# A fused decoder with masked attention: two rounding operations of the expert weights done by GpSimd instead of VectorE, with a second buffer

**Profile.** The page is one execution under the profiler, slowest core; times in us unless marked ns, Lnnn a source line. Parts: engine busy times, 40 slices in busy tenths (PEclk is TensorE's granted clock), DMA queues, the critical chain, the costliest instruction groups (busy, mean ns, idle before and its releaser), DMA issues. The chain is left out here.

```text
span 2068.0 us, 29847 instructions
## 1 busy us (share of the span) xinstructions
PE 1658.9 (80%) x8274; PEld 1095.3 (53%) x8294; DVE 1223.0 (59%) x2787; ACT 892.3 (43%) x2810; POOL 689.4 (33%) x662
## 2 busy tenths in 40 slices
PE   4877778665455478878999999999998777999965
PEld 3555533342232256645666666666665654777743
DVE  2888679769796645545666656666565231323255
ACT  3666600142251177745455554555445211333311
POOL 0333266214225501134344343443433065000174
PEclk9999989666686699989999999999999788999987
DMA  3111800010122100210000000000010432333332
GB/s 102 42 38 51 322 18 0 0 37 30 46 87 72 46 13 13 87 38 6 9 8 5 5 5 8 8 5 5 5 49 0 154 97 96 104 104 104 93 104 85
DMA packets 68347, 108.56 MB, mean 52 GB/s; under 512 B 9819, under 2 KB 55515, under 8 KB 67547
## 3 DMA queue, kind: packets, MB, share of 16 engines
q1 hardware_dynamic: 58563, 83.26, 12.0%
q0 software_dynamic: 8704, 23.08, 3.6%
q10 hardware_dynamic: 1008, 1.31, 0.2%
HBM read 60.04 MB, written 41.29 MB: 49 GB/s over the span
## 5 line engine op out<-in xcount | busy, mean ns | idle before, releaser
L1609 ACT ACTIVATE x_prob<-x_s,x_nb,x_rs 128x256 f32<-128x256 f32 x256 | 142.7, 563 | 183.3 <-DVE x_nb L1718 182.9
L507 ACT ACTIVATE a_prob<-a_ps_s,a_nmax 128x128 f32<-128x128 f32 x512 | 181.4, 401 | 17.5 <-DVE a_nmax L598 17.5
L2218 POOL DMA_INDIRECT m_got<-moe_out,m_slot_u x64 | 61.8, 966 | 236.9 <-DMA moe_out<-m_ysb 210.7
L1776 POOL TENSOR_TENSOR xT<-x_own,x_other 128x512 f32<-128x512 f32 x64 | 81.1, 1267 | 161.2 <-DVE x_other L1661 136.1
L1519 PE MATMUL x_s<-x_kT,x_qT 128*128 128x256 f32 x512 | 134.3, 386 | 0.0
L1537 PE MATMUL x_o<-x_pT,x_v 128*128 128x512 f32 x256 | 123.5, 605 | 6.3 <-ACT x_pT L1617 6.3
L1468 PE MATMUL x_F<-w_x_wq,x_xT 128*128 128x512 f32 x256 | 121.9, 599 | 7.1 <-ACT x_kT L1600 7.1
L507 ACT ACTIVATION_READ_ACCUMULATOR a_prob<-a_ps_s,a_nmax 128x1 f32 x512 | 122.9, 240 | 0.0
L1943 PE MATMUL m_bank<-mxq,xT 128*128 128x352 f32 x256 | 97.3, 511 | 31.4 <-DVE m_hs L2136 30.9
L1545 PE MATMUL x_p<-w_x_wo,xT 128*128 128x256 f32 x512 | 113.2, 379 | 0.0
L2150 DVE TENSOR_TENSOR m_h<-m_bank,m_sl 128x176 f32<-128x176 f32 x79 | 27.0, 341 | 142.6 <-ACT m_sl L2096 142.6
(11 more groups left out here) (321 smaller groups left out, 4094.4 us busy)
## 6 DMA issues: line engine op xcount, KB each, us to landing
moe_in<-zero SPq DMA_DIRECT2D x20, 512.0 KB, 14.4
m_xs<-moe_in SPq DMA_DIRECT2D x79, 128.0 KB, 2.1
moe_out<-m_ysb SPq DMA_DIRECT2D x79, 128.0 KB, 1.7
a_wv<-in_L_ffn_mxw SPq DMA_DIRECT2D x12, 512.0 KB, 3.7
w_ex_gu<-in_L_ffn_expert_gu SPq DMA_DIRECT2D x1, 5632.0 KB
mx_out<-mx_ysb SPq DMA_DIRECT2D x10, 512.0 KB, 3.2
a_xs<-X SPq DMA_DIRECT2D x32, 128.0 KB, 3.1
w_ex_down<-in_L_ffn_expert_down SPq DMA_DIRECT2D x1, 2816.0 KB
```

The lines of the kernel that those rows point to most:

```text
L507: m = nc.scalar.activation(prob[:, h, :], ps_s[:, bank, at, :], ACT.Exp, bias=nmax[:, bank, at:at + 1], accum_out=sums[u][:, h:h + 1])
L1609: m = nc.scalar.activation(prob[i % 2][:, e, :], ps_s[i % 2][:, e, :], ACT.Exp, bias=nb[:, h:h + 1], scale=rs[u][:, h:h + 1], accum_out=su ...
L1776: nc.gpsimd.tensor_tensor(qr[:, j], own[j % 2][:], other[j % 2][:], ALU.add).then_inc(S["q_ready"], 1)
```

**Starting point.**

- time, median of 3 runs: 2072.57 us (2071.29 to 2075.77)
- the profiled execution: 2069.81 us, span 2068.0 us
- busy in the span: TensorE (PE), VectorE (DVE), ScalarE (ACT), GpSimd (POOL): 1658.9, 1223.0, 892.3, 689.4 us
- granted TensorE clock, mean of the span: 0.898 of full speed
- busy from 130 to 176 us (46.00 us): PE, DVE, ACT, POOL: 37.07, 38.12, 28.28, 14.84 us
- granted TensorE clock in that stretch: 0.85
- GpSimd's rstd operation in the attention stages (L692), mean: 0.55 us
- VectorE's wait for it, from 54.8 to 221.9 us: 12.0 us, 11 times

**Task.**

```python
x = _layernorm(x + _L0_attn_ref(x, ...))      # x is (16, 128, 256); 16 heads, causal
...
def mxfp8_qdq(x):                              # blocks of 32 share a power-of-two scale
    xb = x.reshape(shp[:-1] + (shp[-1] // BLOCK, BLOCK))
    amax = jnp.max(jnp.abs(xb), axis=-1, keepdims=True)
    exp = jnp.floor(jnp.log2(jnp.where(amax > 0, amax, 1.0)))
    scale = jnp.exp2(jnp.clip(exp - E4M3_MAX_POW2, -127.0, 127.0))
    q = jnp.clip(xb / scale, -E4M3_MAX, E4M3_MAX).astype(jnp.float8_e4m3fn)
    return (q.astype(x.dtype) * scale).reshape(shp)
...
w13q = mxfp8_qdq(w13)                          # (8, 512, 256)
w2q = mxfp8_qdq(w2)                            # (8, 256, 256)
```

**Change tried.** The addition and the subtraction of the rounding go from VectorE to GpSimd. VectorE's `mx_round` now ends with the powers of two, in one of two buffers `wm`. GpSimd adds them at the end of the period, after rstd; it subtracts them and scales the block back in the next period, ahead of the next block's first scaling. VectorE rounds block i only when block i - 2 has been subtracted, and it no longer waits for the end of its own block.

```diff
--- before.py
+++ after.py
@@ -255,9 +255,7 @@
 
     nc.vector.tensor_scalar(m.bitcast(I32), v.bitcast(I32), EXPONENT, None, ALU.bitwise_and)
     link(nc.vector.tensor_scalar(v, v, 448.0, -448.0, ALU.min, ALU.max))
-    link(nc.vector.tensor_scalar(m, m, 2.0 ** -6, ROUND, ALU.max, ALU.mult))
-    link(nc.vector.tensor_tensor(v, v, m, ALU.add))
-    return nc.vector.tensor_tensor(v, v, m, ALU.subtract)
+    return nc.vector.tensor_scalar(m, m, 2.0 ** -6, ROUND, ALU.max, ALU.mult)
 
 
 WG, WROWS, BL = 12, 4, 32
@@ -319,11 +317,11 @@
             mx_dram, mxq = mxw
             NBL = WROWS * D // BL
             wv = [sb(f"wv{u}", [P, NBL, BL]) for u in range(2)]
-            wm, wamax = sb("wm", [P, NBL, BL]), sb("wamax", [P, NBL])
+            wm, wamax = [sb(f"wm{u}", [P, NBL, BL]) for u in range(2)], sb("wamax", [P, NBL])
             wscale, winv = ([sb(f"{n}{u}", [P, NBL]) for u in range(2)] for n in ("wscale", "winv"))
             wv_in = [sem(f"wv_in{u}") for u in range(2)]
-            winv_ready, wscaled, wrounded, wq_ready, dmx = (
-                sem("winv_ready"), sem("wscaled"), sem("wrounded"), sem("wq_ready"), sem("dve_mx"))
+            winv_ready, wscaled, wmagic, wadded, wrounded, wq_ready, dmx = (
+                sem("winv_ready"), sem("wscaled"), sem("wmagic"), sem("wadded"), sem("wrounded"), sem("wq_ready"), sem("dve_mx"))
 
         with nc.Block() as block:
             @block.sync
@@ -627,7 +625,7 @@
                     cb.end()
 
                 if mxw:
-                    cw = Chain(dve, dmx, 6)
+                    cw = Chain(dve, dmx, 4)
 
                 def weight_scales(i, u):
                     cw.start(i)
@@ -636,8 +634,8 @@
 
                 def weights_rounded(i, u):
                     dve.wait_ge(wscaled, i + 1)
-                    mx_round(nc, cw.link, wv[u][:], wm[:]).then_inc(wrounded, 1)
-                    dve.wait_ge(wrounded, i + 1)
+                    dve.wait_ge(wrounded, count(i - 1))
+                    mx_round(nc, cw.link, wv[u][:], wm[u][:]).then_inc(wmagic, 1)
                     cw.end()
 
                 def period(k, u, has):
@@ -675,7 +673,13 @@
                     pool.wait_ge(winv_ready, i + 1)
                     nc.gpsimd.tensor_tensor(wv[u][:], wv[u][:], bcast(winv[u][:, :], BL), ALU.mult).then_inc(wscaled, 1)
 
+                def weights_added(i, u):
+                    pool.wait_ge(wmagic, i + 1)
+                    nc.gpsimd.tensor_tensor(wv[u][:], wv[u][:], wm[u][:], ALU.add).then_inc(wadded, 1)
+
                 def weights_out(i, u):
+                    pool.wait_ge(wadded, i + 1)
+                    nc.gpsimd.tensor_tensor(wv[u][:], wv[u][:], wm[u][:], ALU.subtract).then_inc(wrounded, 1)
                     pool.wait_ge(wrounded, i + 1)
                     nc.gpsimd.tensor_tensor(mxq[:, bass.ds(i, 1), :].rearrange("p a (n k) -> p (a n) k", k=BL), wv[u][:],
                                             bcast(wscale[u][:, :], BL), ALU.mult).then_inc(wq_ready, 1)
@@ -684,12 +688,15 @@
                     quantise = mxw and (not isinstance(k, int) or 2 <= k < NB - 2)
                     if has(-1):
                         spread_reciprocals(k - 1)
+                    if mxw and (not isinstance(k, int) or 3 <= k < NB - 1):
+                        weights_out(k - 3, 1 - u)
                     if quantise:
                         weights_scaled(k - 2, u)
-                        weights_out(k - 2, u)
                     if has(-1):
                         pool.wait_ge(ve_ready, k)
                         nc.gpsimd.tensor_tensor(rstd[:, 0:1], ve[:, 0:1], g["mhalf"][:, 0:1], ALU.pow).then_inc(rstd_ready, 1)
+                    if quantise:
+                        weights_added(k - 2, u)
 
                 periods(pool, period, *span)
```

**Outcome.** About level: a run takes 0.15% more time than it did.

The changed kernel takes 2077.45 us (median of 20 runs, 2074.72 to 2078.96), the kernel before 2074.85 us (20 runs, 2069.80 to 2078.73) beside it. The ratio is 1.0015, with a 95% interval of 1.0009 to 1.0021: slower by about 3 us, which is 0.15%, where 18 us less had been forecast.

A forecast was written before the change was run, and what follows sets the result against it. VectorE bounded the weight-quantising stretch at 15.19 us a tile; a GpSimd-VectorE loop of 13.65 us would replace it. Twelve tiles gaining 1.54 us each give 18 us, so 2054.5 us, range 2046 to 2062 us.

The forecast's parts named there:

- VectorE bounds the time of one row tile: Where the twelve weight blocks are quantised, VectorE was taken as the bound, one row tile taking 15.19 us before the change.
- the two operations off its list free 2.45 us of it: Moving addition and subtraction off VectorE saves 2.45 us a tile, plus a wait of about 0.5 us before rstd.
- GpSimd's list becomes a loop with VectorE and sets the tile, 13.65 us: GpSimd's 9.68 us from rstd to first scaling, VectorE's 2.05 and 1.41 us, and handoffs set each weight-block tile.
- The row loads, requested later, land about when TensorE wants them: Row loads wait for a block leaving one tile later, yet arrive about on time; TensorE has some microseconds of slack.
- The cost of GpSimd's addition and subtraction, 2.35 us each: Each operation moved to GpSimd takes 2.35 us, like its only operation on two full 128x1024 tensors.
- the sum of the loop: Per weight-block tile: 9.68 us of GpSimd, 2.05 and 1.41 us of VectorE, some 0.5 us handoffs, 13.65 us in all.
- The way named for a slower end: VectorE's work on the same memory stretches GpSimd's two new operations to 4 us each: loop 17 us, kernel about 2094; slower 0.07.

**Why the prediction was wrong.**

The main cause: two VectorE operations that the change does not touch do not run beside GpSimd's long operations but end only with them, and the change puts GpSimd's work beside both. The operation that normalises each tile went from 0.41 to 2.44 us, as it waits out GpSimd's new addition; the first operation on the scales of each weight block went from 0.18 to 1.79 us in the median, as it waits out GpSimd's last multiplication, which moved to that place. Together they put 42 us on VectorE, more than the 29.4 us that the change takes off it. With the normalisation replaced by reductions that copy, a form that does not wait, and all else as in the changed kernel, the time was 2052.7 us, 0.9914 of the kernel before (0.9896 to 0.9931). That kernel leaves out the normalisation in the first stage; in the kernel before, the same replacement and that of the scale operations saved nothing (2074.3 us against 2071.6). With the order changed so that GpSimd's addition no longer meets the normalisation, and nothing left out, the ratio was 0.9947 (0.9930 to 0.9963).

Point by point:

- VectorE bounds the time of one row tile, and the two operations off its list free 2.45 us of it: right as far as the runs show. With the normalisation in the form that does not wait, the tile fell from 15.19 to 13.27 us.
- GpSimd's list becomes a loop with VectorE and sets the tile, 13.65 us: right, once nothing is held. With the normalisation replaced the tile was 13.27 us, with the scale operations replaced as well 13.45 us, and that last kernel took 2053.5 us against 2071.6 us before, 18 us less, as forecast.
- The row loads, requested later, land about when TensorE wants them: right to within little. In that last kernel TensorE waited for them five times between 54.8 and 200 us of its span, 2.3 us in all.
- The cost of GpSimd's addition and subtraction, 2.35 us each from the one operation with two full operands: right, 2.36 us.
- The step that failed: the sum of the loop. It took every VectorE operation at its duration of before, as if it ran freely beside GpSimd, and allowed 0.5 us for all handoffs. In the changed kernel, the normalisation ends with GpSimd's addition. What VectorE does next, the write of the normalised tile and the reciprocal of the softmax sums, can only then follow, and GpSimd's spread waits for it: 3.37 us pass from the start of the addition to that of the spread, against 2.32 us with the normalisation replaced. In the same way the last scale step and the reciprocal of the scale can only follow the multiplication, so 2.63 us pass from its start to that of the next block's scaling, against 1.87. That is 1.05 and 0.76 us; with 0.4 us in which the residual sum came late for TensorE's output, it is the whole difference between 13.2 and 15.4 us, the lengths of one tile with the normalisation replaced and of one in the changed kernel.
- The way named for a slower end was a meeting of the two engines, but with its wrong side: GpSimd's two new operations were to stretch to 4 us each. They kept 2.36 us, and VectorE's were held. That the kernel did end slower is not this rival come true: its price, 2094 us, had another mechanism, and the meeting that did happen had no price at all.

The Trainium skill has the rule: in "SBUF — State Buffer", section "Who interferes with whom", VectorE's second pair of ports is GpSimd's own, a tensor-with-scalar operation can take both, and whichever of the two engines starts first holds the pair for its whole instruction. This case's trace agrees: the normalising operation starts 0.07 us behind the addition and ends 0.15 us behind its end. The same section of the Trainium skill says that a reduction never contends. The trace agrees: the one of 1.21 us did not stretch beside the subtraction. The Trainium skill's "VectorE: DVE Perf Modes", section "Mode 2×_2P", wants the outermost counts of input and output both even or equal for the mode that takes both ports. The run in which the scale operation had counts of 36 and 3 agrees, with 0.19 us against 1.79.

The trace of the kernel before had a sign of it, in the convolution stage, where GpSimd multiplies beside VectorE. This view of line L830 gives the minimum, median and maximum of one operation on 128x128:

```profile
L830 DVE SCALAR_TENSOR_TENSOR conv_toep<-w_conv_anti,w_conv_d,w_conv_toep x16: 329/524/2391, 267.8 to 372.7; 128x128 f32<-128x128 f32 x16
```

An engine's operation of one shape that varies sevenfold, up to the duration of a GpSimd operation (2.3 us there), is worth asking about before work is moved to GpSimd. The timeline of that stage bears it out:

```profile
302.83 4.56 POOL L738 TENSOR_TENSOR conv_kv<-w_conv_ctxT 128x1024 f32 x2 [1.39 <-PE conv_y L764]
302.91 2.35 DVE L830 SCALAR_TENSOR_TENSOR conv_toep<-w_conv_anti,w_conv_d,w_conv_toep 128x128 f32<-128x128 f32 x1
...
311.07 0.34 DVE L830 SCALAR_TENSOR_TENSOR conv_toep<-w_conv_anti,w_conv_d,w_conv_toep 128x128 f32<-128x128 f32 x1
```

The eight long ones of the sixteen, 0.70 us and more, all start during a GpSimd multiplication; the eight short ones, about 0.33 us, run where GpSimd is idle. This operation has two full operands and is not of the tensor-with-scalar form. That GpSimd holds it is read from the trace; no run changed it.

**What to carry to other kernels.**

Before work goes from VectorE to GpSimd, list the VectorE instructions that will run beside it, and reckon that a tensor-with-scalar instruction from SBUF to SBUF ends only with the GpSimd operation that it meets: here one on 32 numbers grew by 1.6 us. Not each is held (one on a single number in each partition kept its 0.15 us), and the trace suggests that an instruction of another form, with two full operands, is held too, so look for both in the profile of the kernel before. Then ask what waits behind the held instruction: the loss here was not the 42 us of longer instructions as such, but the 1.8 us of each tile by which GpSimd's own next operations came later. Place the GpSimd work beside reductions, statistics and operations that read PSUM, the memory of TensorE's results, as the kernel with the addition ahead of rstd did (0.9947 of before, against 1.0015). In the profile, look for an instruction whose mean has grown though its shape has not: the time is shown as busy, and no list of waits names it.

**What the runs showed of the hardware beyond that.**

The hold is on the form, not on the work. The same bitwise operation took 1.79 us in the median with 32 elements in and out, and 0.19 us with 36 elements in one row going out to 3 rows of 12, beside the same GpSimd work. That run changed the number of elements, the rows and the gap between them together; which of the three frees the operation was not separated.

The kernel before already showed that the one-number operation ahead of rstd is not held. There it runs in the midst of GpSimd's last multiplication and takes the same 0.15 us, in all twelve blocks:

```profile
200.77 1.91 POOL L680 TENSOR_TENSOR mxq<-a_wv,a_wscale 128x1024 f32 x1 [5.15 <-DVE a_wv L260]
...
201.99 0.15 DVE L154 TENSOR_SCALAR a_ve<-a_mv 128x1 f32<-128x1 f32 x1
```

A GpSimd operation with two full operands of 128x1024 takes 2.36 us, against 1.91 us where one of them is a broadcast of 32 numbers.
